# Decoder layer on eight cores: four key tiles per attention unit summed by accumulating DMA instead of on TensorE

## Chip, cores and metric

The kernel runs on all 8 cores of one Trainium2 chip. Each core computes 512 of the 2 x 2048 rows of the output; nothing is exchanged between cores. The metric is the device time in microseconds of the slowest core.

## What is computed

```python
def attn(x, W_q, W_k, W_v, W_o):          # 16 heads of 32, x is (2, 2048, 512)
    Q, K, V = apply_rope(proj(W_q)), apply_rope(proj(W_k)), proj(W_v)
    scores = jnp.einsum('bhqd,bhkd->bhqk', Q, K) / jnp.sqrt(32.0)
    attn = jax.nn.softmax(scores, axis=-1)
    out = jnp.einsum('bhqk,bhkd->bhqd', attn, V)
    return out.transpose(0, 2, 1, 3).reshape(b, s, D) @ W_o.T
...
x = x + attn(layernorm(x), W_q, W_k, W_v, W_o)
x = x + cross(layernorm(x), ctx, ctx)     # gelu(x @ ctx.T) @ ctx, 77 context rows
x = x + ffn(layernorm(x))                 # binary weights, scale, bias, clip
```

The change touches the denominator of the softmax alone: the sum of the exponentials over the 2048 keys, for every query and head.

## The kernel before

After the projections (up to some 140 us) the attention runs in 8 units (`NU`). A unit is one half of the core's 512 queries (256, `QH`) for one chunk of 4 heads, over 16 key tiles (`KT`) of 128 keys; a key tile of a unit is a step, 128 steps in all. Per step TensorE multiplies keys by queries in two halves of two heads (L1190), ScalarE takes the exponential into `pr` (L1299), and TensorE multiplies values by it (L1214, two steps at a time, two to three steps behind) into bank `OV` of PSUM. `pr` is a ring of `NP = 6` tiles of 128 x 1024 float32, 512 KB each, so the exponential of step s overwrites the tile of step s - 6, and waits until that tile is read by everyone.

The sum over keys is made in two ways. For the tiles of `pool_tiles(u)`, which are 0, 1, 3, 4, 6, 7, 9, 10 and 12 of a unit, GpSimd adds the whole tile to a partial sum `psum_p` (L1451, 8 adds for 9 tiles). For the other seven, 2, 5, 8, 11, 13, 14 and 15, TensorE multiplies the tile by a block of ones (`row_sums`, L1199), right behind its value products, into the second half of bank `OV`. With the last tile of the unit it does the same for `psum_p`. Then ScalarE copies `OV` out (`evacuate`, L1275), at the third tile of the next unit; VectorE inverts the sums (L1349), GpSimd multiplies (L1434, ahead of tile 11's place in its program) and later subtracts a low part (L1429). The last unit is divided otherwise: GpSimd and VectorE (`dve_tiles`, `psum_d`, L1337) take most tiles.

Beside this, TensorE computes rough scores of units to come in bursts of four products (L333), whose maxima VectorE takes (L343); the maxima go by small DMAs (L365) into a row of the stacked queries. SyncE issues all DMAs of the attention, in the order of a sorted list of events: the maxima rows, and three loads of 512 KB of keys into `ks` (L307) for the next chunk. From the second such group on they wait until the scores of the unit that last used the buffer are done (`stacks.load_keys` behind `sp.wait_ge(sc, ...)`), which is at the start of each unit. Every engine works its own program in order; a wait holds all that stands behind it. Records of a float32 product count two for one (8 for four products), those of a float16 product one.

Of the kernel before, what the change touches and what calls it, by code (L numbers as in the profile page):

```python
# [62 lines left out]
def pool_tiles(u):  # L63

    return (0, 1, 3, 4, 6, 7, 9, 10, 12) if u < NU - 1 else (0, 1, 3, 5, 7, 9, 11, 13)


def dve_tiles(u):

    return () if u < NU - 1 else (2, 4, 6, 8, 10, 12)  # L70


def invert_at(u):


    return (4, 6, 8, 10) if u < NU - 2 else (3, 4, 5, 6)
# [1037 lines left out]
def attend(block, sb, sem, proj, evac, ps, ident, v_all, mxs, stacks, ring, late, out):  # L1114


    with ExitStack() as st:
# [9 lines left out]
        aT = sb("aT", [P, CH, NQ], F32, st)  # L1127
        aP = sb("aP", [P, 2, CH, NQ], F16, st)
        ks1_ones, sc, ex, pv, od_ok = (sem(n) for n in ("ks1_ones", "sc", "ex", "pv", "od_ok"))
        ps_p, ps_d, rc_ok, on_ok, a_hi, a_lo = (sem(n) for n in ("ps_p", "ps_d", "rc_ok", "on_ok", "a_hi", "a_lo"))  # L1130
        tl = Tail(sb, sem, ring, ident, late, stacks.km, aP, a_lo, out, st)

# [10 lines left out]
        @block.sync  # L1143
        def _(sp):
            for ok in stacks.ones_ok:
                sp.wait_ge(ok, 1)
            sp.wait_ge(proj, 2 * len(JOBS) + KT)
            sp.wait_ge(late.signed, 1)
            sp.wait_ge(late.w_lo, 1)
            sp.dma_start(ks[1][MR:MR + 1, :, :], ks[0][MR:MR + 1, :, :]).then_inc(ks1_ones, 16)  # L1150
            events = [(0, "high", CH - 1), (0, "late", 0), (NSTEP, "out", 0)]
            events += [(max(0, KT * (first_unit(i) - 1)) + 0.25, "keys", i) for i in range(1, len(CHUNK_OF_LOAD))]
            events += [(USE_AT["mm", u, 0, 0][1] + 0.5, "row", u) for u in range(1, NU)]
            for _, kind, u in sorted(events):
                if kind == "late":
                    late.load(sp)
                elif kind == "high":
                    stacks.load_high_keys(sp, u)
                elif kind == "keys":
                    if u >= 2:  # L1160

                        sp.wait_ge(sc, 2 * KT * first_unit(u - 1))
                    stacks.load_keys(sp, u)
                elif kind == "row":
                    mxs.store(sp, qs, u)
                else:
                    tl.store(sp, 0)
            tl.store(sp, 1)
            sp.wait_ge(tl.o_out, 16 * NT * HALVES)

        @block.tensor
        def _(pe):
            def scores(s, half):
                u, k = s // KT, s % KT
                f, c = unit(u)
                if half == 0 and s == 0:
                    for ok in stacks.ones_ok:
                        pe.wait_ge(ok, 1)
                    pe.wait_ge(stacks.qs_in, stacks.QUERY_LOADS)
                if half == 0 and s == KT * first_unit(1):  # L1180
                    pe.wait_ge(ks1_ones, 16)
                if half == 0 and k == 0:
                    pe.wait_ge(mxs.m_in[u % 2], mxs.ROW * (u // 2 + 1))
                    stacks.wait_keys(pe, u)
                after(pe, ex, 2 * s + half - len(SC_BANKS) + 1)
                if 2 * s + half < len(SC_BANKS):
                    pe.wait_ge(evac, KT - len(T_BANKS) + 2 * s + half + 1)
                for i in range(2):
                    h = 2 * half + i
                    ins = pe.matmul(ps[:, sc_bank(s, half), i * QH:(i + 1) * QH], ks[load_of(u) % 2][:, h, k * P:(k + 1) * P],  # L1190
                                    qs[:, f, c * HC + h, :], start=True, stop=True)
                ins.then_inc(sc, 1)

            def heads(sums):
                return [sums[:, h * QH:(h + 1) * QH] for h in range(HC)]

            def row_sums(p, bank, col, start):
                for h in range(HC):
                    ins = pe.matmul(ps[h * DK:(h + 1) * DK, bank, col:col + QH], ones[:, :], p[h],  # L1199
                                    start=start, stop=start, skip_group_check=True, tile_position=(0, h * DK))  # L1200
                return ins

            def values(s):
                u, k = s // KT, s % KT
                c = unit(u)[1]
                p = [pr[:, s % NP, h // 2, (h % 2) * QH:(h % 2 + 1) * QH] for h in range(HC)]
                if s == 0:
                    pe.wait_ge(evac, KT)
                if k == 0:
                    after(pe, od_ok, u)  # L1210
                pe.wait_ge(ex, 2 * s + 2)
                for h in range(HC):
                    d0 = (c * HC + h) * DK
                    ins = pe.matmul(ps[h * DK:(h + 1) * DK, OV, 0:QH], v_all[:, k, d0:d0 + DK], p[h],  # L1214
                                    start=(k == 0), stop=(k == KT - 1), skip_group_check=True, tile_position=(0, h * DK))
                if k not in pool_tiles(u) + dve_tiles(u):
                    ins = row_sums(p, OV, QH, False)
                if k == KT - 1 and dve_tiles(u):
                    pe.wait_ge(ps_d, adds_before(dve_tiles, u + 1))
                    ins = row_sums(heads(psum_d[:, :]), OV, QH, False)  # L1220
                if k == KT - 1:
                    pe.wait_ge(ps_p, adds_before(pool_tiles, u + 1))
                    ins = row_sums(heads(psum_p[:, u % 2, :]), OV, QH, False)
                ins.then_inc(pv, 1)

            def do(use):
                if use.kind == "mm":
                    mxs.burst(pe, use)
                elif use.kind == "wo":
                    tl.attention_out(pe, 0, use.t, range(CH), use)  # L1230
                elif use.kind == "ff":
                    tl.feed_forward(pe, 1, use.t, use)
                else:
                    {"xt": tl.turn, "ctx": tl.context_scores, "co": tl.context_out}[use.kind](pe, use)

            def keep_busy():

                pe.wait_ge(ex, 2 * NSTEP)
                for _ in range(IDLE_PRODUCTS):
                    pe.matmul(ps[:, SC_BANKS[0], :], late.wfT[:, 0, 0:P], late.wfT[:, 0, :], start=True, stop=True)  # L1240

            pe.wait_ge(ones_ok, 1)
            for s in range(NSTEP):
                scores(s, 0)
                for use in STEP_USES[s]:
                    do(use)
                for t in range(NT):
                    if s == EARLY_OUT[t]:
                        tl.attention_out(pe, 1, t, range(CH - 2))
                scores(s, 1)  # L1250
                if s >= VALUES_LAG and s % VALUES_AT_ONCE == VALUES_AT_ONCE - 1:
                    for i in range(max(0, s - VALUES_LAG - VALUES_AT_ONCE + 1), s - VALUES_LAG + 1):
                        values(i)
            early, rest = STEP_USES[NSTEP], STEP_USES[NSTEP + 1]
            values(NSTEP - 2)
            for use in early:
                do(use)
            values(NSTEP - 1)
            for t in range(NT):
                tl.attention_out(pe, 1, t, range(CH - 2, CH - 1))  # L1260
            for t in range(NT):
                tl.attention_out(pe, 1, t, range(CH - 1, CH))
            for t in range(NT):
                tl.feed_forward(pe, 0, t)
            for use in rest:
                if use.kind == "xt" and use.k == 1 and use.t == 0:
                    keep_busy()
                do(use)

        @block.scalar  # L1270
        def _(act):
# [15 lines left out]
            for s in range(NSTEP):  # L1287
# [3 lines left out]
                for half in range(2):  # L1291
                    act.wait_ge(sc, 2 * s + half + 1)
                    if half == 0:
                        after(act, pv, s - NP + 1)
                        if s >= NP and (s - NP) % KT in pool_tiles((s - NP) // KT):
                            act.wait_ge(ps_p, adds_done(pool_tiles, s - NP))
                        if s >= NP and (s - NP) % KT in dve_tiles((s - NP) // KT):
                            act.wait_ge(ps_d, adds_done(dve_tiles, s - NP))
                    act.activation(pr[:, s % NP, half, :], ps[:, sc_bank(s, half), :], ACT.Exp, scale=SM_SCALE).then_inc(ex, 1)  # L1299
# [125 lines left out]
        def _(pool):  # L1425
# [10 lines left out]
            for s in range(NSTEP):  # L1436
# [3 lines left out]
                if k in pool_tiles(u)[1:]:  # L1440
# [7 lines left out]
                    else:  # L1448
                        pool.wait_ge(ps_p, adds_before(pool_tiles, u) + i - 1)
                        first = acc  # L1450
                    pool.tensor_tensor(acc, first, pr[:, s % NP, :, :].rearrange("p a n -> p (a n)"), ALU.add).then_inc(ps_p, 1)  # L1451
                if u >= 1 and k == invert_at(u - 1)[-1] + 5:
                    low(u - 1)
                if s == 10:
# [69 lines left out]
```

## Time and profile before

| | |
|---|---|
| median of 3 runs | 371.49 us (370.88 to 387.86) |
| the profiled execution's own time | 370.26 us |
| span of the slowest core in it (core 2) | 368.5 us |
| spans of the 8 cores | 361.6 to 368.5 us |
| busy PE, DVE, ACT, POOL | 89%, 71%, 56%, 65% of the span |

PE is TensorE's products, PEld its weight loads, DVE VectorE, ACT ScalarE, POOL GpSimd, SPq the queue in which SyncE issues DMAs. A row of a timeline gives start, duration, engine, line, operation, result and sources, how many, and in brackets the idle time ahead of it with what ended it. The clock is TensorE's, as a share of 2.4 GHz.

### The profile page before, as it was taken

The page shows a single profiled execution, that of the slowest core. Times are in us where ns is not written, and L with a number is a line of the kernel's source. Part 1 is how long each engine was busy: PE and PEld are TensorE (multiplying, and loading weights), DVE is VectorE, ACT ScalarE, POOL GpSimd, SP SyncE. Part 2 cuts the span into 40 slices and gives each one's busy share as a digit, 9 for nine tenths or more (in the row PEclk, how much of TensorE's full clock was granted, in tenths as well). Part 3 has the DMA queues.
Part 4 walks back from the last instruction along what each step waited for, and adds up shares of the span by engine and source line. Part 5 has one row for each costly group of instructions (what it writes and reads, how often), then busy time and mean ns, then how long its engine had stood idle before and what let it go on. Part 6 is the DMA issues. An engine that isn't in the chain of part 4 may idle for free.

```text
span 368.5 us, 7435 instructions; the slowest of 8 cores (361.6 to 368.5 us)
## 1 busy us (share of the span) xinstructions
PE 328.7 (89%) x2965; PEld 155.5 (42%) x2965; DVE 262.7 (71%) x273; ACT 204.9 (56%) x369; POOL 241.1 (65%) x147
## 2 busy tenths in 40 slices
PE   2789999999999895999999999999999998698782
PEld 1335455433333341444444444444444455344341
DVE  4979678657778873768777876877778634662887
ACT  1453773231151565677777677777677659836120
POOL 7128798899003295879699797896988946633211
PEclk9999999999999998999999999999999999779998
DMA  6996373537990069200702506107043000000003
GB/s 176 257 335 239 101 220 117 164 129 194 221 251 6 4 130 254 53 2 2 173 2 61 113 2 142 32 16 159 0 109 65 2 4 1 2 0 2 0 0 116
DMA packets 18570, 35.50 MB, mean 96 GB/s; under 512 B 2187, under 2 KB 11675, under 8 KB 17640
## 3 DMA queue, kind: packets, MB, share of 16 engines
q1 hardware_dynamic: 18536, 35.02, 36.8%
q8 instruction: 24, 0.39, 0.4%
q14 instruction: 10, 0.08, 0.1%
HBM read 28.69 MB, written 6.29 MB: 95 GB/s over the span
## 4 chain that ended last, share of the span: by engine, by line
PE 62%; DVE 15%; DMA 8%; ACT 5%; SPq 3%; POOL 3%; issue 3%; DVEq 0%; ACTq 0%
PE ps L1190 13%; PE ps L1214 13%; PE ps L679 11%; PE ps L650 8%; PE ps L1199 6%; DVE rmax L343 6%; PE ps L333 6%; DMA v_all<-in_wq 5%; PE ps L927 2%; ACT pr L1299 2%; DMA fbi<-in_fbias 2%; DMA qs<-mrow 1%; SPq L365 1%; DVE xT L1075 1%; PE ps L614 1%
## 5 line engine op out<-in xcount | busy, mean ns | idle before, releaser
L343 DVE TENSOR_REDUCE rmax<-ps 128x4 f32<-128x2048 f32 x64 | 146.8, 2293 | 52.4 <-PE ps L333 52.4
L1299 ACT ACTIVATE pr<-ps 128x512 f32<-128x512 f32 x256 | 136.4, 603 | 48.8 <-PE ps L1190 48.4
L1451 POOL TENSOR_TENSOR psum_p<-psum_p,pr 128x1024 f32<-128x1024 f32 x55 | 130.5, 2373 | 29.1 <-ACT pr L1299 24.1
L1190 PE MATMUL ps<-qs,ks 97*128 97x256 f16 x512 | 80.7, 279 | 11.1 <-ACT pr L1299 10.4
L1214 PE MATMUL ps<-pr,v_all 128*32 128x256 f32 x1024 | 74.1, 393 | 0.0
L1190 PEld LDWEIGHTS ps<-qs,ks 97*128 97x128 f16 x512 | 39.6, 98 | 57.9 <-ACT pr L1299 36.6
L650 PE MATMUL ps<-xT,wkT 128*128 128x512 f16 x192 | 43.4, 379 | 2.2 <-DVE xT L535 2.1
L679 PE MATMUL ps<-wvT,xT 128*128 128x512 f16 x192 | 44.4, 380 | 0.0
L1214 PEld LDWEIGHTS ps<-pr,v_all 128*32 128x32 f32 x1024 | 27.1, 111 | 25.8 <-issue 11.4
L1451 POOL TENSOR_TENSOR psum_p<-pr 128x1024 f32<-128x1024 f32 x8 | 18.9, 2360 | 23.6 <-ACT pr L1299 23.6
L1199 PE MATMUL ps<-pr,ones 128*32 128x256 f32 x408 | 31.6, 381 | 0.0
L333 PE MATMUL ps<-km,qm 32*128 32x512 f16 x256 | 25.6, 386 | 5.4 <-DVE rmax L343 4.4
L650 PEld LDWEIGHTS ps<-xT,wkT 128*128 128x128 f16 x192 | 18.6, 98 | 23.3 <-issue 1.9
L679 PEld LDWEIGHTS ps<-wvT,xT 128*128 128x128 f16 x192 | 17.5, 98 | 22.8 <-issue 3.9
L728 ACT ACTIVATE v_all<-ps 128x512 f32<-128x512 f32 x16 | 9.5, 595 | 30.5 <-PE ps L679 30.5
L802 POOL TENSOR_TENSOR pair<-by_cos,pair 128x1024 f16<-128x1024 f32 x10 | 21.3, 2132 | 0.0
L797 POOL TENSOR_TENSOR by_cos<-by_cos,by_sin 128x512 f32<-128x512 f32 x10 | 14.0, 1399 | 9.9 <-DVE by_sin L549 9.9
L723 ACT ACTIVATE pair<-by_cos 128x1024 f16<-128x1024 f32 x10 | 10.5, 1054 | 13.7 <-POOL by_cos L798 11.4
L333 PEld LDWEIGHTS ps<-km,qm 32*128 32x128 f16 x256 | 7.4, 91 | 23.8 <-issue 23.8
L1349 DVE RECIPROCAL rc<-od 128x64 f32<-128x64 f32 x28 | 14.9, 537 | 3.4 <-ACT od L1275 3.4
L1199 PEld LDWEIGHTS ps<-pr,ones 128*32 128x32 f32 x408 | 13.4, 111 | 9.1 <-issue 0.5
L716 ACT ACTIVATE xT<-ps 128x512 f16<-128x512 f32 x16 | 9.3, 593 | 13.6 <-PE ps L614 13.6
(107 smaller groups left out, 310.3 us busy)
## 6 DMA issues: line engine op xcount, KB each, us to landing
ks<-k_scr SPq DMA_DIRECT2D x21, 512.0 KB, 7.8
k_scr<-pair SPq DMA_DIRECT2D x32, 128.0 KB, 2.3
xin<-in_x SPq DMA_DIRECT2D x2, 1024.0 KB, 15.4
qs<-q_scr SPq DMA_DIRECT2D x6, 256.0 KB, 9.3
km<-k_scr SPq DMA_DIRECT2D x3, 512.0 KB, 14.1
xin<-in_x SPq DMA_DIRECT2D x2, 512.0 KB, 6.8
v_all<-in_wk SPq DMA_DIRECT2D x2, 512.0 KB, 9.5
tab<-in_cos SPq DMA_DIRECT2D x4, 256.0 KB, 15.2
```

Source lines behind the costliest of these rows:

```text
L333: ins = pe.matmul(self.ring.ps[:, RING[0] + h, :], self.stacks.qm[rows, c, f * QH + use.qt * P:f * QH + (use.qt + 1) * P], self.stacks.km[ ...
L343: dve.tensor_reduce(self.rmax[:, use.u % 2, :, use.qt, use.kb], self.ring.ps[:, RING[0]:RING[0] + HC, :], AX_X, ALU.max).then_inc(self.rin ...
L650: ins = pe.matmul(ps[:, into, :], wT[m][:, r, c, col:col + P], xT[:, k, n, c, :], start=(c == 0 and i == 0), stop=(c == CH - 1 and i == 2))
L679: ins = pe.matmul(ps[:, into, :], xT[:, r, n, c, t * P:(t + 1) * P], wT[2][:, k, c, :], start=(c == 0 and j == 0), stop=(c == CH - 1 and j ...
L797: pool.tensor_tensor(by_cos[:, q % 3, 0, :], by_cos[:, q % 3, 0, :], by_sin[:, q % 2, 1, :], ALU.subtract).then_inc(re_ok, 1)
L802: pool.tensor_tensor(pair[:, q % 2, 1, :, :], by_cos[:, q % 3, :, :], pair[:, q % 2, 0, :, :], ALU.subtract).then_inc(plo, 1)
L1190: ins = pe.matmul(ps[:, sc_bank(s, half), i * QH:(i + 1) * QH], ks[load_of(u) % 2][:, h, k * P:(k + 1) * P], qs[:, f, c * HC + h, :], star ...
L1199: ins = pe.matmul(ps[h * DK:(h + 1) * DK, bank, col:col + QH], ones[:, :], p[h], start=start, stop=start, skip_group_check=True, tile_posi ...
L1214: ins = pe.matmul(ps[h * DK:(h + 1) * DK, OV, 0:QH], v_all[:, k, d0:d0 + DK], p[h], start=(k == 0), stop=(k == KT - 1), skip_group_check=T ...
L1299: act.activation(pr[:, s % NP, half, :], ps[:, sc_bank(s, half), :], ACT.Exp, scale=SM_SCALE).then_inc(ex, 1)
L1349: dve.reciprocal(rc[:, q0:q0 + w], sums).then_inc(rc_ok, 1)
L1451: pool.tensor_tensor(acc, first, pr[:, s % NP, :, :].rearrange("p a n -> p (a n)"), ALU.add).then_inc(ps_p, 1)
```

## The change

For the first seven units tiles 2, 5, 8 and 11 (`dma_tiles`) leave TensorE. SyncE copies tile 2 from `pr` into `psum_d` by a plain DMA; GpSimd then issues three DMAs with `accum_op=ALU.add`, which add tiles 5, 8 and 11 to `psum_d`. Each waits for the one before. `psum_d` goes through `row_sums` once with the last tile of the unit. The exponentials that overwrite these four tiles wait for the DMA that reads them. The lines below the new functions move by 9 and more: L1190 becomes L1207, L1199 L1216, L1214 L1231, L1299 L1325, L1451 L1477.

```diff
+def dma_tiles(u):
+    return (2, 5, 8, 11) if u < NU - 1 else ()
+def moved_before(u):
+    return sum(max(0, len(dma_tiles(i)) - 1) for i in range(u))
...
 # SyncE
+            events += [(KT * u + dma_tiles(u)[0] + 0.3, "copy", u) for u in range(NU) if dma_tiles(u)]
...
+                elif kind == "copy":
+                    s = KT * u + dma_tiles(u)[0]
+                    sp.wait_ge(ex, 2 * s + 2)
+                    if u:
+                        sp.wait_ge(pv, KT * u)
+                    sp.dma_start(psum_d[:, :], pr[:, s % NP, :, :].rearrange("p a n -> p (a n)")).then_inc(copied, 16)
...
 # TensorE
-                if k not in pool_tiles(u) + dve_tiles(u):
+                if k not in pool_tiles(u) + dve_tiles(u) + dma_tiles(u):
                     ins = row_sums(p, OV, QH, False)
+                if k == KT - 1 and dma_tiles(u):
+                    pe.wait_ge(moved, 16 * moved_before(u + 1))
+                    ins = row_sums(heads(psum_d[:, :]), OV, QH, False)
...
 # ScalarE
+                        if s >= NP and (s - NP) % KT in dma_tiles((s - NP) // KT):
+                            v, i = (s - NP) // KT, dma_tiles((s - NP) // KT).index((s - NP) % KT)
+                            if i == 0:
+                                act.wait_ge(copied, 16 * (v + 1))
+                            else:
+                                act.wait_ge(moved, 16 * (moved_before(v) + i))
...
 # GpSimd
+                if k in dma_tiles(u)[1:]:
+                    i = dma_tiles(u).index(k)
+                    pool.wait_ge(ex, 2 * s + 2)
+                    if i == 1:
+                        pool.wait_ge(copied, 16 * (u + 1))
+                    else:
+                        pool.wait_ge(moved, 16 * (moved_before(u) + i - 1))
+                    pool.dma_start(psum_d[:, :], pr[:, s % NP, :, :].rearrange("p a n -> p (a n)"), accum_op=ALU.add).then_inc(moved, 16)
```

GpSimd's program of one unit in the middle, from the add of tile 1 to that of the next unit's tile 1, before (the rows with psum_p<-psum_p,pr are the adds of the later tiles, aT is the multiplication, aP the low part):

```order
L1451 TENSOR_TENSOR psum_p<-pr 128x1024 [waits pv,ex]
L1451 TENSOR_TENSOR psum_p<-psum_p,pr 128x1024 [waits ps_p,ex] x6
L1434 TENSOR_TENSOR aT<-od,rc 128x256 [waits rc_ok]
L1451 TENSOR_TENSOR psum_p<-psum_p,pr 128x1024 [waits ps_p,ex]
L1429 TENSOR_TENSOR aP<-aT,aP 128x256 [waits a_hi]
L1451 TENSOR_TENSOR psum_p<-pr 128x1024 [waits pv,ex]
```

And the same stretch now, in which the DMAs are the accumulating ones of tiles 5, 8 and 11:

```order
L1477 TENSOR_TENSOR psum_p<-pr 128x1024 [waits pv,ex]
L1477 TENSOR_TENSOR psum_p<-psum_p,pr 128x1024 [waits ps_p,ex] x2
L1485 DMA psum_d<-pr 128x1024 [waits copied,ex]
L1477 TENSOR_TENSOR psum_p<-psum_p,pr 128x1024 [waits ps_p,ex] x2
L1485 DMA psum_d<-pr 128x1024 [waits moved,ex]
L1477 TENSOR_TENSOR psum_p<-psum_p,pr 128x1024 [waits ps_p,ex] x2
L1460 TENSOR_TENSOR aT<-od,rc 128x256 [waits rc_ok]
L1485 DMA psum_d<-pr 128x1024 [waits moved,ex]
L1477 TENSOR_TENSOR psum_p<-psum_p,pr 128x1024 [waits ps_p,ex]
L1455 TENSOR_TENSOR aP<-aT,aP 128x256 [waits a_hi]
L1477 TENSOR_TENSOR psum_p<-pr 128x1024 [waits pv,ex]
```

The six adds that stood in a row are split in three pairs, with a DMA behind each pair, the last of them behind the multiplication.

SyncE's program from one group of key loads to the next, before:

```order
L307 DMA ks<-k_scr 32x4x2048 [waits sc]
L307 DMA ks<-k_scr 32x4x2048 x2
L365 DMA qs<-mrow 1x8x32 [waits row_ok]
L365 DMA qs<-mrow 1x8x32 x3
L307 DMA ks<-k_scr 32x4x2048 [waits sc]
```

And now, with the copy of tile 2:

```order
L316 DMA ks<-k_scr 32x4x2048 [waits sc]
L316 DMA ks<-k_scr 32x4x2048 x2
L1182 DMA psum_d<-pr 128x1024 [waits pv,ex]
L374 DMA qs<-mrow 1x8x32 [waits row_ok]
L374 DMA qs<-mrow 1x8x32 x3
L316 DMA ks<-k_scr 32x4x2048 [waits sc]
```

The copy stands right behind the three key loads of its unit, ahead of the row of maxima.

## Rows read from the trace of the kernel before

**Rows 1.** Cores: the slowest, and the two dies.
```profile
core 2: 368.5 us, clock 0.976
...
die 0 (median of its cores): 365.3 us, clock 0.981
die 1 (median of its cores): 366.1 us, clock 0.979
```

**Rows 2.** Windows, one unit: length, busy us (instructions) by engine, clock, DMA share, GB/s.
```profile
207.40:231.40 24.00, 22.76 (x286) 11.03 (x284) 18.17 (x14) 17.75 (x34) 20.07 (x11) 1.00 0.31 67
```

**Rows 3.** Timeline of POOL, one unit and the start of the next.
```profile
227.47 2.36 POOL L1451 TENSOR_TENSOR psum_p<-pr 128x1024 f32<-128x1024 f32 x1 [1.66 <-ACT pr L1299]
231.38 14.89 POOL L1451 TENSOR_TENSOR psum_p<-psum_p,pr 128x1024 f32<-128x1024 f32 x6 [1.55 <-ACT pr L1299]
246.23 0.73 POOL L1434 TENSOR_TENSOR aT<-od,rc 128x256 f32<-128x256 f32 x1
246.91 2.37 POOL L1451 TENSOR_TENSOR psum_p<-psum_p,pr 128x1024 f32<-128x1024 f32 x1
249.24 0.67 POOL L1429 TENSOR_TENSOR aP<-aT,aP 128x256 f16<-128x256 f32 x1
251.40 2.35 POOL L1451 TENSOR_TENSOR psum_p<-pr 128x1024 f32<-128x1024 f32 x1 [1.49 <-ACT pr L1299]
```

**Rows 4.** Timeline of PE: products between two score products, in one pair of steps.
```profile
217.56 0.64 PE L1214 MATMUL ps<-pr,v_all 128*32 128x256 f32 x8
218.02 0.61 PE L1199 MATMUL ps<-pr,ones 128*32 128x256 f32 x8
218.45 0.61 PE L1214 MATMUL ps<-pr,v_all 128*32 128x256 f32 x8
```

**Rows 5.** Timeline of ACT at the start of the same unit.
```profile
225.33 2.07 ACT L1299 ACTIVATE pr<-ps 128x512 f32<-128x512 f32 x4 [0.32 <-PE ps L1190]
228.75 0.60 ACT L1275 ACTIVATE od<-ps 128x512 f32<-128x512 f32 x1 [1.35 <-PE ps L1199]
229.24 2.06 ACT L1299 ACTIVATE pr<-ps 128x512 f32<-128x512 f32 x4
```

**Rows 6.** DMA issues: tensor, count, KB each, median us from issue to landing.
```profile
k_scr<-pair SPq DMA_DIRECT2D x32, 128.0 KB, 2.3
...
xin<-in_wf SPq DMA_DIRECT2D x1, 1024.0 KB, 5.6
...
qm<-q_scr SPq DMA_DIRECT2D x1, 512.0 KB, 4.7
...
out<-y SPq DMA_DIRECT2D x2, 256.0 KB, 2.1
```

**Rows 7.** Groups of instructions: a small operation on POOL.
```profile
L1018 POOL TENSOR_TENSOR rstd<-var,power 128x1 f32<-128x1 f32 x5 | 2.7, 557 | 1.6 <-DVE var L1053 1.6
```

**Rows 8.** Timeline of SPq: the key loads of two units.
```profile
223.57 1.26 SPq L307 DMA_DIRECT2D ks<-k_scr  x3
...
247.22 2.29 SPq L307 DMA_DIRECT2D ks<-k_scr  x3
```

**Rows 9.** Windows around the first of these groups of loads, as in rows 2.
```profile
224.00:231.00 7.00, 6.88 (x100) 3.37 (x92) 4.59 (x3) 5.33 (x12) 4.17 (x3) 1.00 0.95 208
231.00:232.00 1.00, 1.00 (x14) 0.50 (x6) 1.00 (x1) 0.66 (x2) 0.62 (x1) 1.00 0.66 131
```

**Rows 10.** Windows of two stretches in which PE stood, and what followed, as in rows 2.
```profile
138.60:143.00 4.40, 0.04 (x1) 0.05 (x2) 0.08 (x1) 2.54 (x6) 0.70 (x1) 0.99 1.02 315
143.00:146.60 3.60, 3.60 (x30) 1.21 (x34) 1.89 (x1) 2.43 (x5) 3.00 (x2) 0.53 1.03 195
315.00:318.00 3.00, 0.01 (x1) 0.00 (x0) 2.05 (x3) 2.90 (x7) 2.90 (x2) 0.84 0.00 0
318.00:327.00 9.00, 8.83 (x43) 3.52 (x47) 5.08 (x7) 4.06 (x9) 2.86 (x1) 0.50 0.00 0
```

**Rows 11.** Timeline of POOL at the end of the first unit.
```profile
151.60 2.38 POOL L1451 TENSOR_TENSOR psum_p<-psum_p,pr 128x1024 f32<-128x1024 f32 x1
155.48 2.36 POOL L1451 TENSOR_TENSOR psum_p<-pr 128x1024 f32<-128x1024 f32 x1 [1.50 <-ACT pr L1299]
```

**Rows 12.** Timeline of POOL at the start of the seventh and of the eighth unit.
```profile
275.20 2.36 POOL L1451 TENSOR_TENSOR psum_p<-pr 128x1024 f32<-128x1024 f32 x1 [1.54 <-ACT pr L1299]
...
303.19 2.36 POOL L1451 TENSOR_TENSOR psum_p<-pr 128x1024 f32<-128x1024 f32 x1 [1.62 <-ACT pr L1299]
```

More of the change, by code:

```diff
@@ L1129, in attend @@
         ks1_ones, sc, ex, pv, od_ok = (sem(n) for n in ("ks1_ones", "sc", "ex", "pv", "od_ok"))
+        copied, moved = sem("copied"), sem("moved")
         ps_p, ps_d, rc_ok, on_ok, a_hi, a_lo = (sem(n) for n in ("ps_p", "ps_d", "rc_ok", "on_ok", "a_hi", "a_lo"))
```

## Prediction

> **What bounds the kernel now.** I read the cores first: core 2 is the slowest, the dies lie within 1 us of each other, and the clock is about 0.98, so nothing is disturbed [rows 1]. Then the windows, cut by unit. In a unit of 24.0 us TensorE is busy 22.8 us and GpSimd 20.1, VectorE and ScalarE 18 each [rows 2]: TensorE sets the pace, GpSimd has some 4 us of room in it. Then the timeline of GpSimd, because the change puts its new waits there. I call E the moment at which GpSimd adds tile 1 of a unit, which is when that tile's exponential is ready. In the unit with E = 227.47 the adds of tiles 3, 4, 6, 7, 9 and 10 start at E + 3.91 and run back to back for 14.85 us (2.475 each); the multiplication follows, 0.68 to the next start, then tile 12 and the low part, and the next E comes at 251.40, 23.93 us later [rows 3]. The first E after unit 0 is 155.48 and that of the seventh unit 275.20 [rows 11, 12]: (275.20 - 155.48) / 5 = 23.94, so this unit stands for all. GpSimd idles only 1.55 and 1.49 us in it.
>
> **The change, part by part.** *TensorE's row sums.* Four tiles go, one (`psum_d`) comes: three fewer. A tile of row sums delays what follows from 218.02 to 218.45, 0.43 us, at full clock [rows 4]. So 3 x 0.43 = 1.3 us per unit and 9.0 us in seven units, if TensorE still set the pace.
>
> *The copy of tile 2.* Tile 2's exponential is ready about E + 2.8 (the four exponentials from 229.24 to 231.30 are tiles 2 and 3) [rows 5]. SyncE issues the copy then. The three key loads in front of it on its queue run until about 231.7, E + 4.2 [rows 9]. A load of 512 KB lands 4.7 us after issue and one of 256 KB in 2.1 [rows 6]; at 4.7 the copy is there at E + 7.5. GpSimd reaches its first accumulating DMA after tiles 3 and 4, at E + 3.91 + 4.95 = E + 8.86. So the copy costs nothing, covered by these two adds; the cover is 1.3 us thick, and what the copy is later than that is paid once per unit. The maxima row behind it on SyncE comes many steps later and is not late.
>
> *An accumulating DMA.* The trace has no DMA issued by GpSimd and none that adds; both parts are estimates. Time on GpSimd, g: an instruction with next to no data costs 0.56 [rows 7], an add of a whole tile 2.36 [rows 3]; below is 0, were it only passed on. I take 1.0, nearer the small one, since it must write out transfers for 128 rows but touches no data. Issue to landing, t: at least 2.1, as 256 KB of output; it reads tile and partial sum, 1 MB, and writes half, so I take the 1 MB load, 5.6; the upper end is two such one after the other, 11.2 [rows 6]. A landing of zero or less is excluded, since the next one waits for it. A load's 5.6 holds some 0.4 of SyncE's issue (1.26 for three) [rows 8], so start to landing T = 5.6 - 0.4 + 1.0 = 6.2 with the range 2.2 to 12.
>
> *The new loop.* Behind the waiting DMA on GpSimd stand all later adds, and ScalarE's exponentials wait for both. From E: first DMA at 8.86, lands 15.06. Tiles 6 and 7 end at 8.86 + 1.0 + 4.95 = 14.81, so the second DMA starts at 15.06 and lands 21.26. Tiles 9 and 10 and the multiplication end at 15.06 + 1.0 + 4.95 + 0.68 = 21.69; the third starts there and lands 27.89. The exponential of the next unit's tile 1 overwrites tile 11 (six steps back) and waits for just this; its two halves take 1.1 (from about 226.3 to 227.40) [rows 5], with 0.1 for the start. The next E is at 29.1, instead of 23.94: 5.15 us more. TensorE's 1.3 us is not subtracted: nothing of it lies in this loop, and TensorE waits in it.
>
> *Whether each unit pays.* Units 1 to 5: 5 x 5.15 = 25.8. Unit 0 has other work ahead of its third DMA (context and scale of the tail), which then starts no sooner than tile 12's add did, 151.60, plus 2.0 for two earlier g; it lands at 159.8, the exponential was to begin at 155.48 - 1.1 = 154.4 [rows 11]: 5.4. Unit 6 starts at 275.20 and lands its last DMA at 275.20 + 27.89 = 303.09, but the next E was at 303.19 anyway, with the exponential from 302.1 [rows 12]: 1.0. Together 32.2.
>
> *Contention with the key loads.* They are issued when the unit's last scores are done, at 247.22, when GpSimd adds tile 12 [rows 3, 8], and take all DMA engines for 7 us (share 0.95, 208 GB/s) [rows 9]. In the new loop tile 14's exponential waits for the second accumulation (21.26), so the loads come about E + 22.5, and the third accumulation, from 21.7 to 27.9, runs beside them. Of its 5.6 some 3.5 is data (5.6 less the 2.1 of a short transfer) [rows 6]; shared in half that is up to 3.5 more; I take 2.5, five times (units 1 to 5): 12.5. The ends are 0 and 17.5. The Trainium skill (DMA: Bandwidth & Descriptors, Issuing engines are not separate DMA queues) says that transfers started by different engines interleave on the same 16 DMA engines; no run here shows it yet. By it the term stands; were the queues apart it would be 0 and the sum 12.5 lower.
>
> *TensorE's clock.* In the loop TensorE stands for some 5 to 7 us per unit. Where it stood 4.4 us, the next 3.6 ran at 0.53, the 1.2 GHz level; after 3.0 us 9 us ran at 0.50 [rows 10]. Half a clock for 3.6 us costs up to 1.8 us of scores right where the next E + 3.9 is formed. I take 1.5 for six units, 9.0 (0 to 20).
>
> Sum: 32.2 + 12.5 + 9.0 = 53.7. Own time 370.26 + 53.7 = 424.0; the median of the runs is 1.2 above that execution, so 425.
>
> The Trainium skill (DMA: Bandwidth & Descriptors, Anatomy of one DMA) fits a DMA issued from GpSimd as 2.0 us plus bytes over 436 GB/s: an estimate of 3.2 us for 512 KB, against 4.7 in this trace for a plain load from DRAM [rows 6]. With it a unit would be 2.4 us shorter and the sum some 14 us smaller, about 410.
>
> **Rivals.** *The chain of DMAs alone (slower still).* If T is over 6.2 the adds no longer cover anything: the unit is 8.86 + 3T + 1.2. For: the accumulation is a read, an add and a write, with nothing of the kind in the trace. T = 8.5 gives 35.6, 11.6 more, so 370 + 5 x 11.6 + 12 + 7 + 12.5 + 9 = 469; T = 12 gives about 540. Against: 208 to 315 GB/s flow here with ease [rows 9, 10].
>
> *Short transfers (a small loss).* The loop, while T is below g + 4.95, is 8.86 + 2(g + 4.95) + 0.68 + T + 1.2 = 20.64 + 2g + T. With g = 0.56 and T = 4.8 (the 512 KB row with the small g) it is 26.6, 2.6 more; no stall long enough for the clock in most units: 370 + 5 x 2.6 + 3 + 7.5 = 394. With T = 3 it is 24.8, and the time is 376 to 380, about the same as before. For: SBUF lies on both sides. Against: even 128 KB needs 2.3 [rows 6].
>
> *TensorE's relief comes through (faster).* The one mechanism: writing out the transfer does not hold GpSimd's queue, and the landing is as short as that of 256 KB. It decides from 2g + T below 2.2: a gain of 7.4 us is 1.06 per unit, a loop of 22.88, less 20.64. At 2.0 the whole 9 us come, 362. For: GpSimd has 3 us idle per unit [rows 3]. Against: T is then at the lowest row of all, for a quarter of the bytes moved.
>
> *The change does not do what it says.* The order of GpSimd's program has the three DMAs and TensorE's has three groups of row sums fewer, so this has a chance of 0.01 at 371.
>
> **How the numbers follow.** Forecast (loop of 27 to 33 us) 0.60; chain alone 0.20; small loss 0.14, of which 0.03 within 2%; faster 0.03; no change 0.03, the change that does nothing among it. From no change a measurement of this kernel tells about 2% (7.4 us). Faster 0.03, within 2% 0.06, slower 0.91. The range takes the small loss of 394 at its lower end, which leaves 0.09 below, and at its upper end T = 8.5 with the contention, 470, which leaves 0.11 above: 394 to 470.
>
> **What would show it.** In the changed kernel: GpSimd idle ahead of its DMA at L1485 or of the add of tile 1, with ScalarE waiting for a DMA into `psum_d` once per unit, just after the unit's start; units of about 29 to 32 us; landing of the accumulating DMAs some 5 us, the third longer than the first two; the clock at half for some us per unit; 184 records of row sums over `pr` where there were 408, and 56 new ones over `psum_d`. Wrong would be: units below 26 us, no wait of ScalarE on DMA, all three landings alike, or a clock of 1.0 throughout.

## The result, and the profile after

The changed kernel is slower: the ratio of its time to the kernel before is 1.1745, with an interval of 1.1472 to 1.2019, and its executions took 438.3 and 433.6 us. In some executions of any of these kernels the cores of one die run at a lower clock and take longer, so every ratio is of the others alone, and of the profiled executions those of the small accumulations, the plain copies and the relief of both engines are of this kind. The forecast was 425 us, with 394 to 470 for the range. The profiled execution took 438.3 us against 370.26 before, a span of 436.5 us on core 2 against 368.5: 68.0 us more, where the sum had 53.7.

The windows of one unit and of three parts of it, with the columns of [rows 2]: from one add of tile 1 to the next, from the first accumulation to the key loads, the key loads, and the start of the next unit.

```profile
205.74:240.10 34.36, 25.40 (x264) 11.06 (x260) 18.26 (x13) 18.06 (x34) 22.67 (x13) 0.85 0.47 108
...
214.00:226.60 12.60, 11.13 (x127) 5.29 (x130) 10.78 (x8) 9.78 (x18) 12.31 (x8) 1.00 0.45 85
226.60:236.00 9.40, 4.79 (x68) 2.18 (x68) 4.35 (x2) 2.44 (x5) 4.19 (x4) 1.00 0.80 184
236.00:247.00 11.00, 8.12 (x54) 3.01 (x54) 2.75 (x2) 5.03 (x10) 4.80 (x3) 0.53 0.25 82
```

The columns are TensorE's products and weight loads, VectorE, ScalarE and GpSimd. GpSimd works more than before, 22.7 us for 20.1 in [rows 2]. TensorE is busy longer, 25.4 us for 22.8, with fewer products (264 records for 286), as part of them run at half clock. The unit is 34.4 us long instead of 24.0, and in the row of the key loads (226.60 to 236.00) every engine stands for about half the time or more, while the DMA engines are 80% busy.

The timeline of POOL for the same unit, which answers to [rows 3]:

```profile
205.74 2.35 POOL L1477 TENSOR_TENSOR psum_p<-pr 128x1024 f32<-128x1024 f32 x1 [10.37 <-ACT pr L1325]
209.65 2.36 POOL L1477 TENSOR_TENSOR psum_p<-psum_p,pr 128x1024 f32<-128x1024 f32 x1 [1.56 <-ACT pr L1325]
212.54 2.36 POOL L1477 TENSOR_TENSOR psum_p<-psum_p,pr 128x1024 f32<-128x1024 f32 x1 [0.54 <-ACT pr L1325]
214.84 0.86 POOL L1485 DMA_DIRECT2D psum_d<-pr  x1
215.45 5.13 POOL L1477 TENSOR_TENSOR psum_p<-psum_p,pr 128x1024 f32<-128x1024 f32 x2
220.54 0.86 POOL L1485 DMA_DIRECT2D psum_d<-pr  x1
221.14 5.15 POOL L1477 TENSOR_TENSOR psum_p<-psum_p,pr 128x1024 f32<-128x1024 f32 x2
226.25 0.72 POOL L1460 TENSOR_TENSOR aT<-od,rc 128x256 f32<-128x256 f32 x1
226.92 0.86 POOL L1485 DMA_DIRECT2D psum_d<-pr  x1
...
240.10 2.35 POOL L1477 TENSOR_TENSOR psum_p<-pr 128x1024 f32<-128x1024 f32 x1 [9.31 <-ACT pr L1325]
```

The three accumulations are issued at E + 9.10, 14.80 and 21.18 (the sum had 8.86, 15.06 and 21.69), and until there nothing is lost but the issues. Then GpSimd stands for 9.31 us ahead of the next unit's tile 1. What ScalarE waited for there, and SyncE's key loads:

```profile
226.60 1.26 SPq L316 DMA_DIRECT2D ks<-k_scr  x3
...
238.94 1.08 ACT L1325 ACTIVATE pr<-ps 128x512 f32<-128x512 f32 x2 [9.49 <-DMA psum_d<-pr]
```

The landings of these issues: first the third accumulation (issued at 226.92), then the three key loads (226.60, 226.96 and 227.43).

```profile
DMA to landing us min/median/max: 11.9/11.9/11.9
```

```profile
DMA to landing us min/median/max: 5.4/7.8/11.6
```

226.92 + 11.9 is 238.8, and the exponential starts at 238.94. The last of the key loads lands at 227.43 + 11.6 = 239.0, so the two end together. The trace also has the packets of the two queues: q1 is SyncE's, q0 GpSimd's (packets, MB, share of the 16 DMA engines). The two windows are from the issue of the accumulation to 232.4, and from there to 238.6:

```profile
q1 hardware_dynamic: 242, 0.93, 69.0%
```

```profile
q0 software_dynamic: 144, 0.52, 43.3%
q1 hardware_dynamic: 189, 0.65, 39.7%
```

For 5.5 us only the loads' packets move. Then the accumulation's 144 run side by side with the last 189 of the loads. Its first packet comes 5.75 us after issue, and the last 5.8 us after the first. In the second accumulation of the same unit, with nothing beside it, these are 1.44 and 2.7 us. So of the 7.4 us that the third one takes longer, 4.3 are a late start and 3.1 are sharing. Over the third ones of units 1 to 5 the means are 4.8 and 2.5.

Over all issues of the changed kernel, the rows that answer to [rows 6] are:

```profile
ks<-k_scr SPq DMA_DIRECT2D x21, 512.0 KB, 9.5
psum_d<-pr POOLq DMA_DIRECT2D x21, 512.0 KB, 4.7
...
psum_d<-pr SPq DMA_DIRECT2D x7, 512.0 KB, 3.0
```

With no key loads beside it an accumulation of units 1 to 6 lands in 4.5 to 6.0 us, most in 4.5 to 4.7. The third one of units 1 to 5 took 13.0, 11.9, 11.8, 11.5 and 11.4.

The second loss is in unit 0. The timeline of POOL at its fifth tile, and the landing of the copy that SyncE issued at 133.13, right behind 1 MB of x and the other late loads:

```profile
148.10 1.08 POOL L1485 DMA_DIRECT2D psum_d<-pr  x1 [13.19 <-DMA psum_d<-pr]
```

```profile
DMA to landing us min/median/max: 14.4/14.4/14.4
```

**Where the 68 us are.** The first E after unit 0 is 171.91 against 155.48 [rows 11]: 16.4. The seventh unit starts at 342.35 against 275.20 [rows 12], so units 1 to 5 took 170.4 against 119.7: 50.7, or 10.1 each. Unit 6 took 29.8 against 28.0: 1.8. The rest took 1.0 less. Together 67.9 (E is the add of tile 1, as in the prediction). The units took 33.2 to 35.1 us, above the 29 to 32 that the prediction had among its signs.

### The profile page after: what moved, and what is told of

Read it like the earlier page. It is cut to its first block, busy times and chain, and to the rows that moved or that the text cites. A ratio compares the mean times of both kernels' runs of the same rounds, so it can differ in the third digit from the quotient of the medians.

```text
span 436.5 us, 7154 instructions; the slowest of 8 cores (423.7 to 436.5 us)
## 1 busy us (share of the span) xinstructions
PE 340.1 (78%) x2797; PEld 152.6 (35%) x2797; DVE 262.7 (60%) x273; ACT 206.5 (47%) x369; POOL 259.2 (59%) x168
## 4 chain that ended last, share of the span: by engine, by line
PE 33%; DMA 27%; POOL 15%; DVE 12%; issue 6%; ACT 5%; SPq 1%; POOLq 0%; DVEq 0%; ACTq 0%
DMA psum_d<-pr 23%; POOL psum_p L1477 12%; PE ps L688 9%; PE ps L659 7%; DVE rmax L352 5%; PE ps L1207 4%; DMA v_all<-in_wq 4%; ACT pr L1325 3%; PE ps L1216 3%; PE ps L342 3%; PE ps L1231 3%; PE ps L936 2%; DVE xT L1084 1%; PE ps L623 1%; POOL by_cos L807 1%
## 5 line engine op out<-in xcount | busy, mean ns | idle before, releaser
L1325 ACT ACTIVATE pr<-ps 128x512 f32<-128x512 f32 x256 | 137.5, 600 | 118.1 <-DMA psum_d<-pr 72.5
L1477 POOL TENSOR_TENSOR psum_p<-psum_p,pr 128x1024 f32<-128x1024 f32 x55 | 135.9, 2470 | 22.2 <-ACT pr L1325 19.9
L1207 PE MATMUL ps<-qs,ks 97*128 97x256 f16 x512 | 89.6, 299 | 20.0 <-ACT pr L1325 19.4
L1231 PE MATMUL ps<-pr,v_all 128*32 128x256 f32 x1024 | 76.8, 417 | 0.0
L1207 PEld LDWEIGHTS ps<-qs,ks 97*128 97x128 f16 x512 | 41.0, 103 | 77.4 <-ACT pr L1325 55.1
L1477 POOL TENSOR_TENSOR psum_p<-pr 128x1024 f32<-128x1024 f32 x8 | 18.8, 2349 | 63.7 <-ACT pr L1325 63.7
L1216 PE MATMUL ps<-psum_d,ones 128*32 128x256 f32 x64 | 7.3, 540 | 40.9 <-DMA psum_d<-pr 40.9
L1231 PEld LDWEIGHTS ps<-pr,v_all 128*32 128x32 f32 x1024 | 28.2, 115 | 28.6 <-issue 14.6
L342 PE MATMUL ps<-km,qm 32*128 32x512 f16 x256 | 27.0, 409 | 12.2 <-DVE rmax L352 12.1
L1485 POOL DMA_DIRECT2D psum_d<-pr x21 | 18.4, 874 | 17.5 <-DMA psum_d<-pr 16.8
L688 PEld LDWEIGHTS ps<-wvT,xT 128*128 128x128 f16 x192 | 17.5, 98 | 22.7 <-issue 3.9
L1216 PEld LDWEIGHTS ps<-psum_d,ones 128*32 128x32 f32 x64 | 1.7, 128 | 44.1 <-DMA psum_d<-pr 43.8
L732 ACT ACTIVATE pair<-by_cos 128x1024 f16<-128x1024 f32 x10 | 10.5, 1054 | 13.7 <-POOL by_cos L807 11.4
```

The source lines that it names most:

```text
L342: ins = pe.matmul(self.ring.ps[:, RING[0] + h, :], self.stacks.qm[rows, c, f * QH + use.qt * P:f * QH + (use.qt + 1) * P], self.stacks.km[ ...
L688: ins = pe.matmul(ps[:, into, :], xT[:, r, n, c, t * P:(t + 1) * P], wT[2][:, k, c, :], start=(c == 0 and j == 0), stop=(c == CH - 1 and j ...
L1485: pool.dma_start(psum_d[:, :], pr[:, s % NP, :, :].rearrange("p a n -> p (a n)"), accum_op=ALU.add).then_inc(moved, 16)
```

## The experiments

**Key loads behind the copy.** All edits are to the changed kernel where nothing else is said.

```diff
-            events += [(max(0, KT * (first_unit(i) - 1)) + 0.25, "keys", i) ...
+            events += [(max(0, KT * (first_unit(i) - 1)) + 2.5, "keys", i) ...
```

> The changed kernel, with each unit's three key loads issued behind the copy of tile 2 instead of ahead of it, so that they no longer run beside the third accumulation. Theory (contention): in the changed kernel the third accumulation of units 1 to 5 lands 11.4 to 13.0 us after issue, where the others take 4.5; moved away, the third lands in about 4.5, the first one in up to 8, as the loads now run from E + 3.5 to about E + 11. A unit should go from 34.2 to about 28 us, the whole from about 436 to about 407 us. Rival (the serial chain of DMAs, the code around them or the clock, not the loads): the third landing or the unit's length stays, the time stays within 5 us of 436.

Measured: 406.8 and 408.2 us, beside a kernel before at 369.4 (median). The third accumulations land in 4.5 to 5.1 us, the first ones of units 1 to 6 in 8.2 to 8.6; units 1 to 5 take 29.3 us in the mean instead of 34.1. The theory holds in the main: the loads now delay another accumulation. But this edit moves the key loads of unit 0 too. SyncE issued them right behind the late copy there; with them moved away the copy lands in 10.9 us instead of 14.4, and unit 0 is 38.5 us long instead of 44.8. So 6.3 of the 29 us gained come from unit 0.

**Unit 0 as before.**

```diff
-    return (2, 5, 8, 11) if u < NU - 1 else ()
+    return (2, 5, 8, 11) if 0 < u < NU - 1 else ()
```

(with the two waits on `copied` counted from unit 1).

> The changed kernel, with unit 0 summed as before (no copy, no accumulation, its seven tiles on TensorE). Theory: unit 0 lost 16.4 us in the changed kernel (first E after it at 171.91 against 155.48), of which some 11 because its copy landed 14.4 us after issue behind the 1 MB load of x and the other late loads. All 16 us should come back, about 420 us. Rival: the late loads and the key loads delay something else in unit 0 or 1 as well, as the keys of the second chunk; then less than 10 us come back.

Measured: 414.5 and 416.6 us, ratio 1.1251 (1.1210 to 1.1291). The first E comes at 152.89 instead of 171.91, 19 us earlier. So the loss of unit 0 comes from its own copy and accumulations; nothing else in it was delayed.

**TensorE's relief alone.** The kernel before, with

```diff
-                if k not in pool_tiles(u) + dve_tiles(u):
+                if k not in pool_tiles(u) + dve_tiles(u) + ((2, 5, 8) if u < NU - 1 else ()):
```

> The kernel before, with the row sums of tiles 2, 5 and 8 left out in the first seven units: they are in no sum. This is TensorE's relief alone (three tiles of row sums fewer) with no DMA and no new wait. Theory: 3 x 0.43 x 7 = 9.0 us less, a ratio to the kernel before of about 0.976, if TensorE sets the pace all through. Rival: the maxima of VectorE (2.29 us of every 2.95 us pair of steps, alternating with TensorE's bursts) take over, and 4 us or less come.

Measured: ratio 0.9931 (0.9908 to 0.9955), 2.5 us. A unit is 23.43 us instead of 23.94. The rival holds in its number: what the change was to win is 2.5 us at best, not 9.0. Over two units (from 207 us on) VectorE's maxima start 2.95 us apart in 8 of 12 turns, in both kernels. Only the longest turns get shorter, 5.28 and 4.85 us to 4.42, so of a unit's three tiles of 0.43 us one or two are won and the rest is waited for.

**Both edits together** (loads behind the copy, unit 0 as before).

> Key loads behind the copy and unit 0 as before, together. Theory: the two are separate, so the gains add: 436 - 16 - 29 = about 391 us, still some 5% above the kernel before, through the loop of three accumulations in turn. Rival: with both gone the loop has enough room and the time is within 2% of before.

Measured: ratio 1.0905 (1.0872 to 1.0938), median 403.4. It is 12 us more than expected (391). A unit is 29.7 us; the first accumulation now waits for the loads in each (8.2 to 8.5, 9.9 in the first), and unit 6, which had lost only 1.8 us, takes 33.8 for 28.0, as the last group of loads runs beside its first accumulation. 5 x 5.8 + 5.8 is 35, and 369.4 + 35 is 404. The expectation took the two gains as separate, and they are not: 6.3 us of the first edit's gain lie in unit 0 and are counted twice, and unit 6 loses what the sum had at nothing.

**Small accumulations.** 1/16 of the bytes:

```diff
-                    pool.dma_start(psum_d[:, :], pr[:, s % NP, :, :].rearrange("p a n -> p (a n)"), accum_op=ALU.add)...
+                    pool.dma_start(psum_d[:, 0:64], pr[:, s % NP, 0, 0:64], accum_op=ALU.add)...
```

> The changed kernel, with the three accumulating DMAs of a unit cut from 1024 to 64 elements per partition (1/16 of the bytes; the rest of tiles 5, 8 and 11 is in no sum). Waits, issues and the number of rows stay. Theory (the bytes cost, and they queue with the bytes of the key loads): free of the loads one lands in about 2.2 us instead of 4.5; the third, beside the loads, in 3 to 5 us instead of 11.9; a unit is 25 to 27 us instead of 34.2, the whole about 390 us, most of what is left being unit 0. Rival: the third accumulation waits for its turn in the queue whatever its size, and lands only when the loads are through, 10 us or more; then a unit stays above 32 us.

Measured: 420.5 us, and 427.2 in the profiled execution. The rows are of core 4 (span 409.8). The landings of the second accumulation of a unit (issued at 180.70) and of the third (187.09), and of the three key loads issued at 186.79, 187.15 and 187.62:

```profile
DMA to landing us min/median/max: 2.2/2.2/2.2
...
DMA to landing us min/median/max: 9.0/9.0/9.0
```

```profile
DMA to landing us min/median/max: 4.7/7.0/10.4
```

The packets of the two queues, from the third one's issue to 192.2, and from there to 196.2:

```profile
q1 hardware_dynamic: 251, 0.96, 86.0%
```

```profile
q1 hardware_dynamic: 180, 0.61, 74.5%
q0 software_dynamic: 144, 0.03, 9.6%
```

Free, the small one takes 2.2 us. Beside the loads it takes 9.0, that is 6.8 more, where the full one takes 7.4 more. So what the loads add does not go with the accumulation's bytes, and the theory falls. The rival holds in one part, as the start is late at this size too: the first packet comes 5.3 us after issue, free 1.4. It does not hold in the other, as the accumulation is through at 196.1, before the last load at 198.0. Nor did its price come out: in units 1 to 5 the third one lands in 9.0, 8.9, 5.1, 8.4 and 8.9 us, and the unit is 29.9 us on this core, not above 32. The 5.1 is the one at 249.89, where only one load was issued ahead of it, the others 0.2 and 1.8 us behind; the next E came 6.3 us later. What delays the start was not shown: the engines may keep to the loads' packets, or GpSimd's may be written late.

**Plain copies in place of accumulations** (without `accum_op`).

> The changed kernel, with the three accumulating DMAs made plain copies from the same queue (tiles 2, 5 and 8 are then in no sum, only tile 11 of the four is). It prices the adding. Theory: the accumulation reads twice what it writes, so a plain copy lands in about 3.3 us instead of 4.5, and the third, beside the key loads, in about 9.5 instead of 11.9, as it has half the reads; about 2.5 us per unit less, some 420 us. Rival: adding costs nothing beside the landing, 4.5 and 11.9 stay, and the time stays within 4 us of 436.

Measured: ratio 1.1418 (1.1332 to 1.1503), median 427.3. A plain copy from the same queue lands in 2.9 us: adding costs 1.6. The third one lands in 10.5 to 12.4 us where it was issued behind the first load, and in 7.6 and 8.2 where it was issued 0.3 us ahead of it (11.4 to 13.0 with the adding). Units 1 to 5 take 31.5 us in the mean, 2.6 less than in the changed kernel, as the theory has it; how much of that is the adding and how much the order of the issues was not separated.

**The loop of DMAs with nothing beside it.**

```diff
+            n = S if i < 2 else 128
-            sp.dma_start(self.ks[i % 2][r * DK:(r + 1) * DK, :, :], src)...
+            sp.dma_start(self.ks[i % 2][r * DK:(r + 1) * DK, :, 0:n], src[:, :, 0:n])...
```

> The changed kernel, with the key loads from the third group on cut to 128 of 2048 keys (most keys of the later chunks are then those of an earlier one). It shows the loop of DMAs with nothing beside it. Theory: all three accumulations land in 4.5 us; from the add of tile 1 the third is issued at 21 us and lands at 25.6, the next add of tile 1 comes at 26.8; units 1 to 5 lose 7.3 us each, the whole about 400 us. Rival: something else than the loads makes the third one slow (its place behind the multiplication, the copy of the sums); then it stays at 11 us and more.

Measured: ratio 1.0731 (1.0585 to 1.0877), 400.2 and 404.2 us. One unit on POOL:

```profile
207.15 2.36 POOL L1478 TENSOR_TENSOR psum_p<-pr 128x1024 f32<-128x1024 f32 x1 [2.49 <-ACT pr L1326]
...
227.55 0.87 POOL L1486 DMA_DIRECT2D psum_d<-pr  x1
228.16 2.65 POOL L1478 TENSOR_TENSOR psum_p<-psum_p,pr 128x1024 f32<-128x1024 f32 x1
230.48 0.96 POOL L1456 TENSOR_TENSOR aP<-aT,aP 128x256 f16<-128x256 f32 x1
234.05 2.36 POOL L1478 TENSOR_TENSOR psum_p<-pr 128x1024 f32<-128x1024 f32 x1 [2.62 <-ACT pr L1326]
```

The idle ahead of tile 1 falls from 9.31 to 2.62 us, and five units take 130.3, 26.06 each. The three accumulations land in 4.5 to 6.1 us, the third in 4.5 to 5.2, and the theory holds. The units lose 2.1 us each by this, not the 7.3 that the expectation wrongly took from its own 26.8 (26.8 less 23.94 is 2.9).

**TensorE kept busy in the wait.**

```diff
+                    for _ in range(18 if 0 < u < NU - 2 else 0):
+                        row_sums([zeros[:, :]] * HC, OV, QH, False)
                     pe.wait_ge(moved, 16 * moved_before(u + 1))
```

> The changed kernel, in which TensorE, instead of standing for some 8 us ahead of the row sums of psum_d, adds 18 groups of row sums of a tile of zeros in units 1 to 5 (nothing is left out). It keeps the clock up. Theory (the clock costs little, because what runs at half clock lies beside GpSimd's adds): the clock stays at 1.0, a unit shortens by 0.2 to 0.5 us only, the whole is within 3 us of 436. Rival, as the prediction had it: 1.5 us per unit, 7 us and more less.

Measured: ratio 1.1784 (1.1700 to 1.1868), the same as the changed kernel within its interval. The windows of two units:

```profile
205.00:240.00 35.00, 31.22 (x432) 15.88 (x428) 18.25 (x13) 17.84 (x34) 22.68 (x13) 1.00 0.54 120
240.00:275.00 35.00, 32.31 (x455) 16.20 (x448) 18.25 (x13) 17.84 (x34) 22.69 (x13) 1.00 0.50 114
```

The clock is 1.00 in these windows, where it was 0.85. Units 1 to 5 take 34.3, 32.5, 34.1, 26.6 and 41.1 us. The last two belong together: in unit 4 the third accumulation was issued 0.9 us ahead of the loads (299.23 against 300.09) and landed in 5.7 us, and in unit 5 TensorE was still at work on the zeros, and its first accumulation was issued at E + 15.88. The mean is 33.7 us for 34.1, as expected. A small price of the clock does show. From E to the first accumulation the changed kernel takes 9.10 us in the two units in which the clock is 0.61 to 0.62 there (units 2 and 3), and here 8.06 and 8.22 at 1.00. So half the clock costs up to 1 us per unit, and no gain is seen in the total.

**Key loads behind the third accumulation.**

```diff
                         sp.wait_ge(sc, 2 * KT * first_unit(u - 1))
+                        sp.wait_ge(ps_p, adds_before(pool_tiles, u))
```

> The changed kernel, with the key loads from the third group on waiting for GpSimd's add of tile 12, so that they are issued some 3 us behind the third accumulation instead of 0.3 us ahead of it. Nothing else moves. Theory (an accumulation lands only after the loads issued ahead of it, not: shares the engines with them): the third accumulation lands in 4.5 to 6 us though the loads run beside its end, a unit is 27 to 28 us instead of 34.2, the whole about 403 us. Rival (shared engines): the loads still take part of it and it lands in 7 us or more; units of 30 us, the whole above 412.

Measured: ratio 1.0835 (1.0775 to 1.0896), median 408.9 beside 377.8 for the kernel before on this chip. The landings of all 18 accumulations of units 1 to 6:

```profile
DMA to landing us min/median/max: 4.5/4.6/5.9
```

The unit is 27.5 us as expected. One wait added to SyncE's program takes away half of the changed kernel's loss. It doesn't by itself tell a late start from sharing, as the loads' data start when the accumulation ends; the packets above do.

**Two accumulations instead of three** (`dma_tiles` 2, 5, 8; unit 0 as before).

> Unit 0 summed as before, and in units 1 to 6 tiles 2, 5 and 8 by DMA, tile 11 back on TensorE: two accumulations. Theory: the second accumulation is issued at about 14.5 us from the add of tile 1 and lands at 19, ahead of the key loads and before the exponential that overwrites tile 8; no landing is waited for, and GpSimd's two issues of 0.6 us stand in its busy run: a unit is 24 to 25 us, the whole 371 to 377 us, ratio 1.00 to 1.02. Rival: any accumulation in the loop costs some us per unit; ratio above 1.03.

Measured: ratio 1.0252 (1.0195 to 1.0310), between what the two expect. A unit is 25.7 us in the mean, and the landings are 4.5 to 6.7. The theory was wrong that no landing is waited for. In each of units 1 to 5 the exponential that overwrites tile 8 waits for the second accumulation, 1.40 to 3.66 us; the longest wait, in the longest unit (28.1 us), is this:

```profile
262.06 1.09 ACT L1325 ACTIVATE pr<-ps 128x512 f32<-128x512 f32 x2 [3.66 <-DMA psum_d<-pr]
```

In two other units GpSimd has 0.50 us idle ahead of tile 1, against 1.5 in [rows 3], and its program is nearly full.

**A mixed version** (tiles 2, 6 and 11 by DMA, tile 6 from GpSimd's share, 5 and 8 on TensorE; unit 0 as before).

> A version made to be faster: unit 0 as before; in units 1 to 6 tile 2 is copied and tiles 6 and 11 accumulated by DMA, tile 6 taken from GpSimd's adds instead of TensorE's, so that GpSimd has one add of 2.4 us less for two issues of 0.6 us and TensorE one group of row sums less. Theory: the relief of TensorE alone gave little because GpSimd's run of adds was next; with both a little shorter and the last accumulation issued before the key loads, a unit is 23.5 us: 2 to 3 us faster than before, ratio 0.992 to 0.996. Rival: the last accumulation falls behind the key loads again, units of 28 us and more, ratio above 1.05.

Measured: ratio 1.0171 (1.0108 to 1.0234). Units are 22.5 to 26.3 us, 24.5 in the mean. The shortest is the one whose last accumulation went out early (at E + 16.2) and landed in 5.0; in the longest it was issued 0.7 us ahead of the loads and landed in 7.0. No version with these DMAs was faster than the kernel before.

**Relief of both TensorE and GpSimd** (as the relief alone, and the add of tile 6 left out).

> The kernel before, with the row sums of tiles 2, 5 and 8 left out as in e3_relief_alone, and GpSimd's add of tile 6 as well (four tiles are in no sum). Theory: what kept the relief of TensorE alone at 0.5 us per unit was GpSimd's unbroken run of six adds from tile 3 to tile 10; with one of them gone as well the unit falls from 23.4 to about 22.6 us, the whole some 8 to 9 us below before, ratio about 0.977. Rival: VectorE's maxima, which alternate with TensorE's bursts, hold the pace; then nothing beyond the first 2.5 us comes, ratio 0.990 or more.

Measured: ratio 0.9928 (0.9882 to 0.9974), no more than the first 2.5 us: the theory falls, the rival holds. A unit is 23.44 us, as with the relief of TensorE alone (23.43). The clock in this stretch is 1.00. The chain of waits in it (start, us, what):

```profile
235.35 2.30 DVE rmax L343
237.66 0.14 issue
237.79 0.42 PE ps L333 x4
...
238.31 2.30 DVE rmax L343
240.61 0.14 issue
240.75 0.40 PE ps L333 x4
```

TensorE's burst waits for VectorE's maxima and the other way round, 2.96 us per turn (238.31 less 235.35), and one turn is made in most pairs of steps. So a pair with such a turn does not get shorter when its row sums go.

## Why the prediction was right in direction, and which terms failed

Slower was right, and so was the place of the wait: TensorE's work shrank, GpSimd's queue and the exponential that overwrites tile 11 came to wait for a serial chain of DMAs. But the chain by itself is a small part of the loss; most of it is what the key loads do to the third link. The time lies in the range. That the sum came as near as 14 us was luck: two terms were too small, by 38.6 us together, and two too large, by 24.2.

| term | predicted | measured | from |
|---|---|---|---|
| unit 0 | 5.4 | 16.4 | E at 171.91 for 155.48 |
| loop, units 1 to 5 | 25.8 | 10.6 | 5 x (26.06 - 23.94), short key loads |
| contention with the key loads | 12.5 | 40.1 | 5 x (34.09 - 26.06) |
| clock | 9.0 | up to 5, within the row above | TensorE kept busy |
| unit 6 and the rest | 1.0 | 0.8 | 1.8 - 1.0 |
| sum | 53.7 | 67.9 | |

The 26.06 comes from another chip than the 23.94 and 34.09; the kernel before took 374.4 us (median) there and 371.5 here, so the split between loop and contention is good to about 1 us per unit, 5 us in the table, and its sum isn't touched by that. The short key loads also ran at clocks of 0.93 to 1.00, so what the half clock costs stands in the row of the contention.

- *TensorE sets the pace, so 9.0 us are there to be won.* Wrong. The relief alone is worth 2.5 us. That TensorE is busy 22.8 of 24.0 us [rows 2] did not mean that its work is the bound: a turn of bursts and maxima, 2.96 us, sets most pairs of steps with the row sums or without them, as the last experiment's chain and the starts of the maxima show, and the row sums had mostly filled that wait.
- *The copy costs nothing.* Right in units 1 to 6 (landing 2.9 to 4.1 against the 4.7 taken), wrong in unit 0, where the cover was looked up for a middle unit only. With 1 MB of x and other late loads ahead of it on SyncE's queue, and three key loads right behind it, it landed in 14.4 us, and still in 10.9 with the key loads moved away.
- *An accumulating DMA.* g = 1.0 was 0.61 to the next start, and the add behind it took 0.28 longer (5.13 for two, 4.85 without a DMA), 0.89 together. T = 6.2 was 4.5 to 4.7 in most and 6.1 at most. The formula of the loop holds with these: 20.64 + 2 x 0.89 + 4.6 is 27.0, measured 26.06 with the unit's first steps somewhat shorter. By the Trainium skill (DMA: Bandwidth & Descriptors, Anatomy of one DMA), 2.0 us plus the bytes over 436 GB/s, a plain copy from GpSimd is an estimated 3.2 us. Measured is 2.9, so this case agrees for the copy. The accumulation takes 1.6 us more than the copy.
- *Contention.* This is the step that failed most: 12.5 us were taken, and 40.1 came, outside the term's own bounds (0 to 17.5). The place was right. The sharing was right in size too, 2.5 us taken per unit and 2.5 measured. What the sum had at nothing is the late start: beside the loads the first packet of the third accumulation comes 4.8 us later than in a free one, in the mean of the five units, and at 1/16 of its bytes it is still 3.3 us. The Trainium skill (same page, Issuing engines are not separate DMA queues) has transfers of different engines interleave. The trace agrees for the second part, in which 144 packets run among 189. For 5.5 us ahead of it only the loads' packets move, and there the measurement decides. What holds the start back is open.
- *Clock.* It fell as forecast (0.53 over 11 us), but mostly where it is covered: the tile 3 add came at E + 3.91 with either clock. The price was taken as 1.5 us per unit without looking for what covers it; the runs show up to 1 us per unit, and no gain in the total with the clock kept up.

## What to carry to other kernels

A transfer on which an engine waits within a few microseconds must be looked up against every bulk load that can be issued shortly ahead of it, in the first round of the loop as well as in a middle one. It should be priced as starting only when most of them have gone, and as sharing with the rest. Two gains measured by separate edits add only if the edits touch separate stretches. An engine at 95% busy is not shown to be the bound: leave its work out and time that before building a way to move it elsewhere. A sum that comes out close can hold a term that is wrong three times over; only experiments on each term tell.

## What was not expected of the hardware

- A 32 KB accumulating DMA took 2.2 us alone and 9.0 us when issued 0.3 us behind the first of three key loads of 512 KB from another engine's queue. A full one issued 0.9 us ahead of such loads took 5.7, one issued 0.3 us behind the first 11.9.
- In the last case its first packet came 5.7 us after issue instead of 1.4; from then on the packets of both queues ran side by side.
- An accumulating DMA of 512 KB within SBUF lands in 4.5 us, a plain one from the same queue in 2.9, one from SyncE in 3.0.
- GpSimd's next instruction starts 0.61 us behind the start of an issue, and an add right behind it takes 2.64 us instead of 2.36.
- Half the clock for some 10 us in each unit of 34 cost up to 1 us per unit, and nothing that shows in the total.
